# Rotary pairs swapped by a transfer in SBUF in place of products with swapped weights

## What was changed

One product each for query and key, the swap by two transfers.

The two products with swapped weights go. ScalarE, no longer VectorE, takes the query and the key out of PSUM with their bias into slots 0 and 1 of `rot`. Two transfers from SBUF to SBUF write the odd partitions of both to the even partitions of slots 2 and 3, and the even to the odd. VectorE then multiplies slots 2 and 3 by the signed sine and slots 0 and 1 by the cosine, each pair in one operation, and GpSimd adds the halves as before. The weights with swapped columns are still loaded. The lists of all engines are new.

```diff
+            def b_swap(b):
+                sp.wait_ge(raw_done, upto(raw_done, b, 2))
+                sp.wait_ge(prob_done, upto(prob_done, b, 0))
+                for row in range(2):
+                    sp.dma_start(rot[row:P:2, 2:4], rot[1 - row:P:2, 0:2]).then_inc(swapped_in, 16)
...
             def scores_of(o, t):
-                return matmul(o, rot[:, 0, tok(t)], rot[:, 2, tok(0, t + 1)], start=True, stop=True)
+                return matmul(o, rot[:, 0, tok(t)], rot[:, 1, tok(0, t + 1)], start=True, stop=True)
...
-                     "b_xt": b_xt, "b_q": project("b_q", W_Q), "b_qs": project("b_qs", W_QS),
-                     "b_k": project("b_k", W_K), "b_ks": project("b_ks", W_KS), "w_vt": w_vt, "w_vo": w_vo, "b_v": b_v,
+                     "b_xt": b_xt, "b_q": project("b_q", W_Q), "b_k": project("b_k", W_K),
+                     "w_vt": w_vt, "w_vo": w_vo, "b_v": b_v,
...
+            def projected(name, k, column):
+                def step(b):
+                    if b == 0:
+                        act.wait_ge(cols_in, 16)
+                        act.wait_ge(w16_cast, V_CHUNKS)
+                    act.wait_ge(prob_done, upto(prob_done, b, 0))
+                    act.wait_ge(Z.full, Z.filled(name, b))
+                    activation(rot[:, k], Z.bank(name, b)[:], ACT.Identity, bias=cols[:, column:column + 1]
+                               ).then_inc(raw_done, 1)
+                return step
...
-            def rotated(name, k, column, done):
-                def step(b):
...
-                    dve.wait_ge(prob_done, upto(prob_done, b, 0))
-                    dve.wait_ge(Z.full, Z.filled(name, b))
-                    STT(rot[:, k], Z.bank(name, b)[:], cols[:, column:column + 1], cos_sin[:, k % 2], ALU.add, ALU.mult
-                        ).then_inc(done, 1)
-                return step
+            def b_turn(b):
+                if b == 0:
+                    dve.wait_ge(rope_in, 16)
+                dve.wait_ge(swapped_in, upto(swapped_in, b, 32))
+                for k in (1, 0):
+                    table = cos_sin[:, k].unsqueeze(1).to_broadcast([P, 2, T])
+                    TT(rot[:, 2 * k:2 * k + 2], rot[:, 2 * k:2 * k + 2], table, ALU.mult).then_inc(turned, 1)
...
-            def rotated_sum(k, rotated_done, done):
+            def rotated_sum(k, done):
                 def step(b):
-                    pool.wait_ge(rotated_done, upto(rotated_done, b, 2))
-                    nc.gpsimd.tensor_tensor(rot[:, 2 * k], rot[:, 2 * k], rot[:, 2 * k + 1], ALU.add).then_inc(done, 1)
+                    pool.wait_ge(turned, upto(turned, b, 2))
+                    nc.gpsimd.tensor_tensor(rot[:, k], rot[:, k], rot[:, 2 + k], ALU.add).then_inc(done, 1)
                 return step
```

The end of TensorE's list, before and after (the last batch and what lies around it):

```diff
-        b_s1.6 b_s02.7 b_s3.5 b_u0.3 b_u1.1 b_ur0.2 b_u2.4 b_u3.6 b_ur1.7 b_xt.5 b_pt0.3 b_pt1.1 b_pt2.5 b_d0 b_pv.2
-        b_d1 c_u4.3 c_u5.1 c_ur2.5 c_u6.4 c_u7.6 c_ur3.7 b_v.23 c_d2 b_q.1 c_d3 b_qs.5 b_k.4 b_ks.6 c_out.7 b_gt.2
-        b_su0.3 b_su1.0 b_sd.1 b_s1.7 b_s02.2 b_s3.5 b_u0.3 b_u1.4 b_ur0.6 b_u2.0 b_u3.3 b_ur1.4 b_pt0.7 b_pt1.2
-        b_pt2.5 b_d0 b_d1 b_pv.6 c_u4.0 c_u5.3 c_ur2.4 c_u6.7 c_u7.2 c_ur3.5 c_d2 c_d3 c_out.6
...
+        b_s02.0 b_s3.4 b_u0.6 b_u1.2 b_ur0.5 b_u2.7 b_ur1.6 b_u3.2 b_xt.1 b_q.0 b_pt0.4 b_pt1.5 b_pt2.7 b_d0 b_k.1
+        b_pv.2 b_su1.6 b_v.04 b_d1 c_u4.5 c_u6.7 c_u5.1 c_ur2.2 c_u7.0 c_ur3.4 b_su0.5 b_gt.1 b_sd.5 b_s1.1 b_s02.6
+        b_s3.2 c_d2 c_d3 b_u0.7 b_u1.0 b_ur0.4 c_out.7 b_d0 b_ur1.0 b_u2.3 b_u3.4 c_u4.1 c_u5.7 c_ur2.6 b_pt0.2
+        b_pt1.3 b_pt2.4 b_d1 b_pv.0 c_u6.2 c_d2 c_u7.3 c_ur3.4 c_d3 c_out.1
```

More of the change, by code:

```diff
@@ L26 @@
 W_Q = W_EXPERT + (E + 1) * EXPERT
-W_QS, W_K, W_KS, W_V, W_O = (W_Q + P * n for n in range(1, 6))
+_, W_K, _, W_V, W_O = (W_Q + P * n for n in range(1, 6))
 W_SU = W_O + P
@@ L38 @@
 V_CHUNK = V_ALL // V_CHUNKS
-C_IG, C_AG, C_A, C_Q, C_QS, C_K, C_KS, C_V, C_O, C_N = range(10)
+C_IG, C_AG, C_A, C_Q, _, C_K, _, C_V, C_O, C_N = range(10)
 GROUP = (2, 4, 4, 4, 2)
@@ L63 @@
[L63 to L67, removed]
@@ new lines @@
+        s_down.4 m_down.5 m_down.0 r_up.61 s_up0.32 s_up1.74 a_xt.5 s_down.0 a_logits.6 s_up0.13 r_up.72 s_up1.45
+        t_st.0 a_xt.6 a_logits.1 s_up1.37 b_xt.2 s_down.4 b_v.06 b_q.1 b_k.5 b_su1.2 b_su0.4 t_st.0 r_up.61 s_up0.54
+        b_sd.2 b_gt.6 g_count.1 m_xt.5 m_xt.3 m_up.65 m_up.30 b_s1.6 b_s02.3 b_s3.5 m_xt.0 b_u0.0 b_u1.0 b_ur0.0
+        b_ur1.6 b_u2.3 b_u3.5 b_xt.0 m_xt.3 b_q.0 b_d0 b_k.3 b_su1.5 b_pt0.6 b_pt1.0 b_pt2.3 b_d1 b_pv.6 c_u6.0
+        c_u4.3 c_u5.4 c_ur2.6 c_u7.3 c_ur3.4 a_xt.6 b_su0.0 a_logits.7 b_v.63 b_s1.4 b_s02.7 b_s3.0 c_d2 c_d3 m_up.56
@@ new lines @@
+        b_sd.3 b_gt.2 m_xt.5 m_down.2 m_down.5 s_down.2 c_out.6 m_xt.4 m_down.7 m_up.04 b_u0.5 m_up.72 b_u1.0 b_ur0.6
+        r_up.57 b_pt0.0 b_pt1.6 b_pt2.5 b_ur1.7 b_d0 b_u2.0 b_pv.6 b_u3.5 m_up.40 c_u4.2 c_u5.6 c_ur2.5 m_xt.7 m_xt.4
+        b_d1 c_u6.2 c_u7.6 c_ur3.0 m_up.74 c_d2 a_xt.5 m_xt.2 m_down.6 m_down.0 a_logits.5 m_down.1 s_up0.26 c_d3
+        m_xt.0 m_down.7 s_up1.51 m_up.24 c_out.6 m_up.30 m_up.75 m_xt.2 m_xt.6 m_down.3 m_up.41 m_xt.0 m_down.7
+        m_down.2 m_xt.6 s_down.5 m_down.3 m_up.40 m_up.17 m_xt.6 m_down.2 m_up.53 m_xt.4 m_down.0 m_up.16 m_xt.7
@@ new lines @@
+        m_down.2 m_up.54 m_xt.3 r_up.01 m_xt.7 m_up.62 m_down.5 m_up.34 m_down.7 s_up0.01 a_xt.6 m_xt.5 m_xt.3
+        s_up1.24 a_logits.7 m_up.65 m_down.3 m_up.70 s_down.2 m_xt.1 m_xt.3 m_down.4 m_down.6 m_up.75 m_down.0 m_xt.2
+        r_up.13 m_up.46 m_up.75 m_down.2 m_up.01 a_xt.3 m_xt.4 m_xt.7 s_up0.26 a_logits.5 s_up1.34 m_up.75 m_down.2
+        s_down.3 m_xt.6 m_xt.0 m_down.7 m_down.4 m_down.1 r_up.25 m_up.36 s_up0.07 m_up.41 m_up.25 a_xt.3 m_xt.0
+        m_xt.4 m_down.6 a_logits.1 m_up.30 m_down.7 s_up1.46 g_count.1 r_up.27 t_st.4 m_up.36 m_xt.2 m_down.5
@@ new lines @@
+        m_xt.5 m_down.1 m_down.6 s_up0.03 m_up.52 b_pt0.1 b_pt1.6 b_pt2.7 b_u0.1 b_u1.6 b_pv.7 b_ur1.1 b_ur0.6 b_u2.5
+        b_u3.0 c_out.7 g_count.6 b_d0 m_up.50 t_st.7 m_up.15 b_d1 c_u4.2 c_u6.1 c_u5.2 c_ur2.3 c_u7.7 c_ur3.2 m_xt.3
+        m_xt.0 m_up.13 b_xt.0 c_d2 b_v.72 b_q.1 b_k.0 b_su1.5 c_d3 b_su0.3 m_xt.7 m_down.2 b_gt.1 m_xt.0 c_out.4
+        m_down.3 s_up1.51 b_sd.7 m_down.2 t_st.0 s_down.3 b_s1.5 b_u0.4 b_s02.1 b_s3.2 b_u1.3 b_ur0.4 m_down.3
+        m_up.43 b_d0 b_u2.4 b_ur1.0 b_u3.5 m_up.12 m_up.45 r_up.10 b_pt0.4 b_d1 b_pt1.1 b_pt2.0 b_xt.4 c_u4.1 b_pv.0
@@ new lines @@
+        b_q.4 m_xt.1 b_v.30 b_k.1 m_up.43 b_su1.0 c_u6.1 c_u5.4 b_gt.2 m_xt.4 c_ur2.2 c_u7.4 c_ur3.5 m_xt.2 m_down.1
+        b_su0.2 c_d2 m_down.4 m_xt.3 c_d3 b_s1.5 b_s02.1 b_s3.2 b_u0.0 m_down.3 b_u1.4 b_ur0.7 m_down.0 m_up.43
+        b_sd.0 c_out.4 b_u2.5 b_ur1.1 b_u3.4 m_up.23 m_up.75 b_pt0.2 b_pt1.4 b_pt2.1 b_d0 b_pv.2 m_xt.4 m_xt.1 m_xt.7
+        m_down.3 m_up.52 b_d1 m_down.4 m_xt.1 c_u6.7 c_u4.3 c_u5.5 c_ur2.2 c_u7.1 c_ur3.4 m_down.3 m_up.52 c_d2 c_d3
+        m_xt.7 m_down.1 m_up.43 c_out.5 m_down.2 m_up.07 m_xt.1 m_down.4 m_xt.3 m_down.5 m_up.20 t_st.1 m_up.73
@@ new lines @@
+        m_xt.4 m_down.5 m_up.20 m_up.17 m_xt.4 m_xt.5 m_down.2 m_down.3 b_xt.0 m_up.14 b_v.52 b_q.3 b_k.7 b_su1.0
+        b_su0.1 b_gt.4 t_st.5 m_up.23 m_xt.7 b_sd.1 m_up.45 m_xt.0 m_down.7 m_down.2 b_xt.4 m_xt.0 m_down.7 b_u0.2
+        b_u1.3 b_ur0.4 b_su1.0 b_s1.5 b_s02.2 b_s3.3 b_su0.7 m_xt.4 m_down.7 m_up.06 m_up.47 b_d0 m_up.04 b_sd.0
+        b_ur1.5 b_u2.2 b_u3.6 b_q.3 b_k.7 c_u4.2 c_u5.6 b_pt0.3 b_pt1.7 b_pt2.5 c_ur2.4 b_d1 b_pv.3 c_u6.7 c_d2
+        b_v.52 c_u7.6 c_ur3.4 m_xt.3 m_xt.7 m_xt.5 m_down.2 m_up.63 m_down.7 b_gt.5 m_down.2 b_s1.6 b_s02.4 b_s3.3
@@ new lines @@
+        c_d2 m_xt.0 m_xt.3 b_v.46 b_q.1 b_k.7 b_su1.5 c_d3 b_gt.4 b_su0.6 m_xt.1 c_out.7 m_down.0 m_down.3 b_sd.2
+        m_down.4 m_down.6 b_u0.7 b_s1.5 b_u1.1 b_ur0.0 b_s02.3 b_s3.4 b_ur1.6 b_u2.7 b_u3.1 b_d0 m_up.07 m_up.10
+        m_up.16 b_d1 c_u4.5 m_xt.7 c_u6.3 c_u5.4 c_ur2.7 m_xt.0 c_u7.5 c_ur3.4 m_down.0 b_pt0.1 b_pt1.7 b_pt2.1
+        m_down.7 b_pv.1 m_up.35 t_st.6 c_d2 c_d3 m_xt.4 m_xt.0 m_down.7 m_down.1 m_up.35 m_up.62 c_out.4 m_xt.0
+        m_down.7 b_xt.1 b_v.36 b_q.5 b_k.0 b_su1.7 m_up.41 b_gt.2 m_up.36 b_su0.5 m_xt.0 m_xt.4 m_xt.1 t_st.2
@@ new lines @@
+        m_down.3 m_down.6 m_up.57 b_sd.0 b_s1.4 b_s02.2 b_s3.1 b_u0.3 b_u1.6 b_ur1.5 b_ur0.3 b_u2.6 b_u3.4 m_xt.7
+        b_xt.2 m_down.1 b_d0 m_up.36 b_pt0.7 b_pt1.2 b_pt2.4 m_up.51 b_pv.3 m_up.72 b_v.45 b_q.6 b_k.1 b_su1.3 b_d1
+        b_gt.7 m_xt.2 c_u6.4 c_u4.5 c_u5.6 c_ur2.1 c_u7.7 c_ur3.2 b_su0.5 m_down.6 c_d2 m_down.1 m_down.4 b_sd.7
+        b_u0.5 b_s1.3 b_u1.2 b_ur0.6 b_s02.1 b_s3.4 c_d3 m_down.5 b_ur1.2 b_u2.6 b_u3.0 m_up.56 b_d0 c_out.3 c_u4.1
+        t_st.3 c_u5.4 c_ur2.0 b_pt0.2 b_pt1.5 b_pt2.2 b_d1 b_pv.5 c_u6.2 c_u7.1 c_ur3.3 m_down.4 b_xt.5 c_d2 b_v.60
@@ new lines @@
+        b_q.2 b_k.4 b_su1.1 b_su0.5 b_gt.3 c_d3 b_sd.6 c_out.0 t_st.2 b_u0.4 b_s1.5 b_s02.3 b_s3.1 b_u1.7 b_ur0.0
```

(73 more changed lines are left out.)

298 lines of the change are left out of this document (91 added, 207 removed).

## The computation

```python
def rope_rotate(x):
    ...
    cos, sin = (jnp.cos(freqs), jnp.sin(freqs))
    xp = x.reshape(x.shape[:-1] + (C // 2, 2))
    x_rot = jnp.stack((-xp[..., 1], xp[..., 0]), axis=-1).reshape(x.shape)
    return x * cos + x_rot * sin
B, T, C = x.shape
Q = rope_rotate(x @ Wq + bq)
K = rope_rotate(x @ Wk + bk)
V = x @ Wv + bv
A = jnp.einsum('btc,bsc->bts', Q, K) / jnp.sqrt(jnp.float32(C))
causal = jnp.tril(jnp.ones((T, T), dtype=bool))
A = jnp.where(causal, A, -jnp.inf)
P = jax.nn.softmax(A, axis=-1)
out = jnp.einsum('bts,bsc->btc', P, V)
return out @ Wo + bo
```

## The kernel as it stood

| what | value |
|---|---|
| time, median of 3 | 956.65 us (955.37 to 960.9) |
| the profiled execution's own time | 956.62 us |
| span of its trace | 954.8 us |
| TensorE busy | 830.9 us (87%) |
| VectorE busy | 682.2 us (71%) |
| ScalarE busy | 591.0 us (62%) |
| GpSimd busy | 340.4 us (36%) |
| DMA | 155.34 MB, 163 GB/s on average |
| the chain that ended last, by engine | PE 43%, DVE 8%, ACT 7%, issue 7%, DMA 5%, POOL 5% |

### Its profile

How to read it: one execution, slowest core, us unless ns; L and a number is a source line. 1 busy time by engine, 2 the same in 40 slices (tenths; PEclk the granted TensorE clock), 3 DMA queues, 4 the chain that set the end, 5 groups by cost and what they waited for, 6 DMA issues and landing times.

```text
span 954.8 us, 15329 instructions
## 1 busy us (share of the span) xinstructions
PE 830.9 (87%) x3941; PEld 554.7 (58%) x3941; DVE 682.2 (71%) x1797; ACT 591.0 (62%) x1139; POOL 340.4 (36%) x329
## 2 busy tenths in 40 slices
PE   4769994887999999998999998989998998987785
PEld 2447863444687776665756565666656755534342
DVE  3867876789525458888787886867774787778764
ACT  2767664585445677677667766565764475564564
POOL 1271017861670058110861571251015711351110
PEclk9989997888999999999999999999999998988996
DMA  8566645434595576644664675483656753243321
GB/s 315 205 198 174 178 140 172 137 100 151 147 258 160 165 197 185 201 132 129 181 214 124 207 215 159 125 265 108 182 161 185 229 172 123 79 122 100 101 73 38
DMA packets 133589, 155.34 MB, mean 163 GB/s; under 512 B 13569, under 2 KB 89089, under 8 KB 133505
## 3 DMA queue, kind: packets, MB, share of 16 engines
q1 hardware_dynamic: 125312, 137.58, 48.3%
q0 software_dynamic: 8192, 16.79, 5.5%
HBM read 114.09 MB, written 40.24 MB: 162 GB/s over the span
## 4 chain that ended last, share of the span: by engine, by line
PE 43%; DVE 8%; ACT 7%; issue 7%; DMA 5%; POOL 5%; SPq 1%; POOLq 0%; DVEq 0%; ACTq 0%
PE bank L823 6%; PE bank L797 6%; PE bank L780 5%; PE bank L785 4%; POOL yg L1536 4%; PE bank L947 4%; PE bank L913 3%; DMA ys<-y_tile 2%; PE bank L854 2%; PE bank L901 2%; ACT relu L1130 2%; PE bank L887 2%; PE bank L924 2%; DMA gates<-gate_scratch 2%; PE bank L849 1%
## 5 line engine op out<-in xcount | busy, mean ns | idle before, releaser
L1536 POOL DMA_INDIRECT yg<-ys,index x128 | 129.5, 1011 | 147.3 <-DMA ys<-y_tile 110.5
L1522 POOL DMA_INDIRECT xs<-xn,index x128 | 130.7, 1021 | 107.4 <-DVE expert_of L1318 70.5
L1362 DVE TENSOR_TENSOR hid_m<-hid_m,bank 128x512 f32<-128x512 f32 x99 | 66.7, 684 | 76.8 <-PE bank L785 61.0
L1130 ACT ACTIVATE relu<-bank 128x512 bf16<-128x512 f32 x192 | 106.2, 606 | 17.6 <-PE bank L924 8.0
L797 PEld LDWEIGHTS bank<-w_tile,hid_m 128*128 128x128 f32 x792 | 99.4, 194 | 23.0 <-issue 14.6
L797 PE MATMUL bank<-w_tile,hid_m 128*128 128x128 f32 x792 | 106.7, 282 | 6.2 <-DVE hid_m L1362 3.8
L780 PE MATMUL bank<-xg,w_tile 128*128 128x256 f32 x396 | 104.0, 385 | 7.9 <-issue 5.1
L1474 DVE TENSOR_TENSOR hid<-relu 128x512 bf16<-128x512 bf16 x192 | 79.2, 424 | 43.0 <-ACT relu L1130 38.2
L785 PE MATMUL bank<-xg,w_tile 128*128 128x256 f32 x396 | 101.6, 379 | 0.0
L1551 POOL TENSOR_TENSOR rstd<-var,minus_half 128x4 f32<-128x4 f32 x32 | 35.5, 1110 | 181.0 <-DVE var L1189 180.8
L1048 ACT ACTIVATE hid_m<-bank 128x512 f32<-128x512 f32 x99 | 59.0, 598 | 62.1 <-PE bank L780 61.8
(11 more groups left out here) (176 smaller groups left out, 1567.0 us busy)
## 6 DMA issues: line engine op xcount, KB each, us to landing
w_tile<-weights SPq DMA_DIRECT2D x99, 384.0 KB
gates<-gate_scratch SPq DMA_DIRECT2D x128, 256.0 KB, 4.3
xs_tile<-xs SPq DMA_DIRECT2D x99, 128.0 KB, 3.6
ys<-y_tile SPq DMA_DIRECT2D x99, 128.0 KB, 3.8
xs<-clear SPq DMA_DIRECT2D x2, 2944.0 KB, 17.1
x_in<-x SPq DMA_DIRECT2D x16, 256.0 KB, 3.0
shared_kept<-shared SPq DMA_DIRECT2D x16, 256.0 KB, 3.2
state_kept<-state SPq DMA_DIRECT2D x16, 256.0 KB, 2.6
```

Source lines behind the costliest of these rows:

```text
L1130: activation(relu16[:, k % 2], Z.bank(name, b)[:], ACT.Relu).then_inc(relu16_done, 1)
L1362: TT(hid_m[:, j % HID_RING], hid_m[:, j % HID_RING], Z.bank("m_up", j, 1)[:], ALU.mult).then_inc(mul_m_done, 1)
L1522: nc.gpsimd.indirect_dma_start(out=xs_dram[g % 2], out_offset=bass.IndirectOffsetOnAxis(ap=at, axis=0), in_=xn0[:, b % XN, n, :], in_offse ...
L1536: nc.gpsimd.indirect_dma_start(out=yg[:, b % 2, c, n, :], out_offset=None, in_=ys_dram[g % 2][0:rows], in_offset=bass.IndirectOffsetOnAxis ...
```

## Measured

Run time went up by 0.79%.

| | before | after |
|---|---|---|
| time, median | 957.84 us (954.22 to 961.22, 8 runs) | 964.15 us (956.73 to 970.82, 8 runs) |
| span of the profiled execution | 954.8 us | 962.7 us |
| TensorE busy / not busy in the span | 830.9 / 123.9 us | 811.4 / 151.3 us |
| TensorE not busy, 200 to 760 us | 39.6 us | 56.8 us |

The ratio after to before is 1.0079, 95% interval 1.0049 to 1.0109: slower by 0.8%. In the two profiled executions TensorE has 19.5 us less to do and stands idle 27.4 us more.

A forecast was written before the change was run, and what follows sets the result against it. The prediction took TensorE as the bound, 92 to 96% busy from 300 to 800 us. Of 29.4 us removed, about 22 us would stay saved mid-run, the end could cost about 3: net about 19 less, 938 us, range 922 to 955.

The forecast's parts named there:

- The step that failed first: Middle, first layer: TensorE 92 to 96% busy, so 12 or so batches keep most of 1.84 us each, about 22 us.
- The end of the run: From 870 us: TensorE busy 64 of 85 us, saved products buy little, and the swap can cost about 3 us.
- The way of queries and keys: Between projections and scores: some 6 us more than before, covered in the middle by the first layer's tile work.
- The sizes: Per kernel: 29.4 us of products leave TensorE; per batch: transfer 5 us, way 6 us longer, two wide VectorE operations 2.7 us.
- That the delay is covered: Middle batches: tile work of the first layer covers some 6 us of added delay between projections and scores.
- The rival in the prediction: Swap queues behind weight loads; 2.5 us new TensorE wait in 16 batches, 40 us against 29, about 967 us; slower 0.14.

The follow-up runs named there:

- Two runs of the short way in the new lists: New lists, two products struck, VectorE's four operations kept, no ScalarE steps or transfers, swap left out: 1002.57 us; with b_gate ahead of the four where neighbours: 990.66 us.

## Looking back

### Why the prediction was wrong

It forecast 938 us from 957, faster; measured were 964 us, slower by 0.8% (0.5 to 1.1%).

**The main cause**: the two struck products of a batch were worth only 0.8%, and what replaced them cost twice that. With the products struck and nothing added (the swap left out), in the lists of before, the kernel took 947.3 us, ratio 0.992. With the changed operations in the new lists but without the transfer it took 956.8 us, ratio 1.000, and with the transfer, as the kernel after, 964.2 us, 1.008. So of the 1.6% that the replacement cost, about half goes to the transfer and half to the longer way through ScalarE and the wide products together with the new lists.

**The step that failed first** is that twelve batches in the middle keep most of the 1.84 us a batch that leave TensorE, about 22 us, because TensorE is busy 92 to 96% there. In the trace with those products struck and nothing added TensorE does 24.5 us less work, and 14.9 us of them have become idle time; the span is 9.6 us shorter. At 757 us, with eleven batches' products (20.2 us) gone, that run is 3.0 us ahead, or 5.0 us counted from its start, which lay 2.0 us behind. A busy share of 94% over 100 us did not make TensorE the bound: for the most part it stood idle in the time that the products had taken. The lists were not made anew for that run, so it shows what the saving gave back in lists made for the kernel before, and not what it could give at best.

**The end of the run**, from 870 us, was forecast to gain little because TensorE is busy only 64 of 85 us there. From the end of batch 13 (860 us before) to the end the lead grew by 2.4 us for two batches' products (3.7 us), and by 4.2 us in the 100 us ahead of that, for three batches' (5.5 us). So the saving was worth more a batch late than in the middle, where TensorE was busier. The projections lay on the chain that ended last. Its shares by line before, from 840 to 955 us (the line is cut by the profile):

```profile
by line: PE bank L823 11.4%; PE bank L947 11.1%; PE bank L913 8.0%; PE bank L901 6.1%; PE bank L924 5.7%; DVE top L1430 5.2%; issue 5.0%; DVE routed_in L1467 4.2%; PE bank L937 3.7%; DMA out<-x 3.3%; ACT relu L1130 3.3%; DMA gates<-gate_scr
```

The projections (L823) are the largest share of it. The busy share of a stretch told neither there nor in the middle what the saving was worth; the chain was to be read.

**The way of queries and keys** from projection to scores was held to be covered in the middle. In the lists of before nothing covers it. Before, VectorE took the products out of PSUM in four operations, and 3.4 us passed from its last three operations to the end of the sums in the last batch. After, two copies by ScalarE, two transfers, two wide operations on VectorE and the sums stand one behind the other, 11.2 us from the key's copy on. Put into the lists of before, the way without its transfer took 971.5 us (ratio 1.018, for 0.992 with the products struck alone), and TensorE waited 20.4 us at the scores for 7.5; about half of the 20.4 us was other steps ahead of the sums in GpSimd's list. With its transfer it took 1043.5 us (1.093): VectorE stood 70.3 us for the 16 transfers, and TensorE 66.7 us at the scores. The Trainium skill, PSUM — Partial Sum Buffer, section Engine vs sequencer instructions, says that matrix products start and complete in program order; the trace agrees, with TensorE standing those 66.7 us at the scores.

**The sizes** were near. The products that leave were put at 29.4 us; struck alone they took 26.9 us off the projections (88.3 to 61.4). The transfer was estimated at 5 us; in the lists of before 3.0 to 5.8 us passed from its issue to VectorE's start, and VectorE waited 4.4 us a batch. The way was put at 6 us longer, and it was about 8 in the last batch. The two wide operations were put at 2.7 us; they take 2.35. The Trainium skill, VectorE: DVE Perf Modes, section on the TRN2 errata, gives (N+151)/0.96 ns for a float32 addition of two tensors, which makes an estimated 1,224 ns for 1,024 elements; the trace has 1,219 ns for the product of that size.

**That the delay is covered was half right.** The new lists bring 1043.5 us down to 964, and after, VectorE waits for the transfer only twice, 4.2 us in all, and TensorE 3.0 us at the scores. But the cover has its own price: TensorE waits 13.0 us for expert weights (1.1 before) and 9.7 us for normalised inputs of the next batch (1.0). These two waits are 19.1 to 23.5 us together in all five runs with the new lists, with the transfer or without, on the long way or the short, and 1.7 to 3.3 us in all four with the old ones. So they come with the new lists and neither with the transfer nor with the way.

**The rival in the prediction**, that the swap queues behind weight loads on the one DMA queue and the scores come late in every batch, has the sign right and the place wrong. After, the first of the two transfers is issued within 0.03 us of the end of the key's copy in every batch, so nothing queues ahead of them, and the scores wait 3.0 us for 6.6 before. What stood was SyncE itself, 107.4 us ahead of the transfers with the rest of its list behind them. A run with transfers of the same size that nothing waits for, held back at the same place, came to 958.9 us (ratio 0.998 to 1.006), which neither shows nor excludes a cost of that hold.

Open: how the 0.8% between the products struck alone and the new lists without the transfer divides between the longer way and the lists; the two waits show that the lists have a part, not what time it is worth. Two runs of the short way in the new lists (1002.6 and 990.7 us) were held up by their own places in VectorE's list and do not tell. Open too is whether the transfer's 0.8% is its delay or its hold on SyncE.
